# Rows of maxima laid by small DMAs instead of TensorE, and a ring of five banks in the last chunk of a cross-attention

## What was changed

For chunks 4 to 14 (BY_DMA) the two rows of `qparts` are written by SyncE's DMAs straight from a new tile `mcols` (128 partitions, high and low part, four blocks): for each block and part one copy of 128 pieces of four bytes, from one column into one row. The maxima of such a chunk are finished in two parts, blocks 0 to 2 and block 3, each with its own small reduction, its own split on GpSimd and its own wait on SyncE; TensorE waits for all eight copies at the first score of the chunk. `max_rows` and ScalarE's copy remain for chunks 0 to 3 and 15. `place_k` moves ahead, the place_q of chunk c+4 comes behind the rows of chunk c, and the loads of wV behind all of them.

In the last chunk the scores go round five banks (LAST): the three of EXP and the two halves of the double bank that took the sums before; the sums, the closing product and the transposes use the other double bank (OFF). The products with V come both sides at once, the closing product moves from step 8 to 12 and the transposes of the normed tile from step 20 to 24. Behind the loop, V is projected ahead of q and k, which wait for the exponentials that free their banks.

```diff
+BY_DMA = range(4, 15)
+def max_parts(c):
+    return (range(0, NBLK - 1), range(NBLK - 1, NBLK)) if c in BY_DMA else (range(0, NBLK),)
+def parts_to(c, part):
+    return sum(len(max_parts(i)) for i in range(c)) + part + 1
...
     for g in range(1, NCHUNK):
-        at.setdefault((g - 1, 30), []).append(("rows", g))
+        if g not in BY_DMA:
+            at.setdefault((g - 1, 30), []).append(("rows", g))
...
+LAST_RING = 5
+CLOSE_AT, MEAN_AT, PARTS_AT = 2, 13, 25
...
+        max_pair_of_sums = MAX_TURN["sums", NCHUNK - 2] % 2
+        LAST = [EXP[(EXP_TURN["s", NCHUNK - 1, 0] + i) % 3] for i in range(3)] + [
+            pairS[max_pair_of_sums][:, i * 512:(i + 1) * 512] for i in range(2)]
...
+            mcols = [xb(f"mcols{i}", [P, 2, NBLK], F32R) for i in range(2)]
...
+            def place_rows(c):
+                for part, blocks in enumerate(max_parts(c)):
+                    sp.wait_ge(mparts_ready, parts_to(c, part))
+                    for blk in blocks:
+                        at = c * CW + blk * P
+                        for n in range(2):
+                            sp.dma_start(qparts[32 + n:33 + n, at:at + P].bitcast(F32),
+                                         mcols[c % 2][:, n, blk:blk + 1].bitcast(F32)).then_inc(rows_in[c % 2], 16)
...
-            q_parts(1, 1)
-            for c in range(8, NCHUNK):
-                place_q(c)
             for s in range(2):
                 place_k(s)
+            q_parts(1, 1)
+            for c in BY_DMA:
+                place_rows(c)
+                if c + 4 < NCHUNK:
+                    place_q(c + 4)
...
+                for part, blocks in enumerate(max_parts(c)):
+                    of = slice(blocks.start, blocks.stop)
+                    pool.wait_ge(mneg_ready, parts_to(c, part))
+                    if c in BY_DMA:
+                        hi, lo = (mcols[c % 2][:, n, of] for n in range(2))
+                        least = mneg[:, c % 2, of]
+                        if c - 2 in BY_DMA:
+                            pool.wait_ge(rows_in[c % 2], 128 * ((c - 2 - BY_DMA[0]) // 2 + 1))
...
+            def last_bank(s):
+                if s < 3:
+                    return exp_bank(("s", NCHUNK - 1, s))
+                if s < LAST_RING:
+                    pe.wait_ge(max_free, MAX_TURN["sums", NCHUNK - 2])
+                else:
+                    have(("s", NCHUNK - 1, s - LAST_RING))
+                return LAST[s % LAST_RING]
...
-                    if s == SUMS_AT and g:
+                    if s == SUMS_AT and 0 < g < NCHUNK - 1:
                         sums(g - 1, max_bank(("sums", g - 1))).then_inc(max_filled, 1)
-                    if s == 2 and g == NCHUNK - 1:
-                        close_T(0)
-                    if s == 8 and g == NCHUNK - 1:
-                        close_product(0)
-                    if s == 20 and g == NCHUNK - 1:
-                        norm_batch_T(3, 0, OFF)
+                    if g == NCHUNK - 1:
+                        if s == CLOSE_AT:
+                            close_T(0)
+                        if s == SUMS_AT:
+                            sums(g - 1, OFF[:, 512:1024]).then_inc(max_filled, 1)
+                        if s == MEAN_AT - 1:
+                            pe.wait_ge(max_free, len(MAX_TURN))
+                            close_product(0)
+                        if s == PARTS_AT - 1:
+                            norm_batch_T(3, 0, OFF)
...
-                        here, there = exp_bank(("s", g, s)), exp_bank(("s", g, s + 1))
+                        here, there = last_bank(s), last_bank(s + 1)
...
-                    for side in (APART if g == NCHUNK - 1 else SIDES_AT[s // 4]).get(s % 4, ()):
+                    for side in (AT_ONCE if g == NCHUNK - 1 else SIDES_AT[s // 4]).get(s % 4, ()):
...
-            pe.wait_ge(max_free, len(MAX_TURN))
             pe.wait_ge(xl_done, 1)
+            values(("v", 0, 0), SB[0])
+            have(("s", G - 1, 28))
             rows_of(0, 0, PJ[0][:, first], first, q_ps)
+            have(("s", G - 1, 29))
             rows_of(0, 1, PJ[1][:, first], first, k_ps)
-            values(("v", 0, 0), SB[0])
...
-                if (blk, kp) == (NBLK - 1, NPAIR_K - 1):
-                    block_max(c, n)
+                if kp == NPAIR_K - 1:
+                    for part, blocks in enumerate(max_parts(c)):
+                        if blk == blocks[-1]:
+                            block_max(c, n, blocks)
```

More of the change, by code:

```diff
@@ L546, in placed @@
                     landed, n = ks_in[what[2] // 4], 24
+                elif what[0] == "rows":
+                    landed, n = rows_in[what[1] % 2], 8 * ((what[1] - BY_DMA[0]) // 2 + 1)
                 else:
@@ L965, in filled @@
                 act.wait_ge(exp_filled, n + 1)
+                if what[0] == "s" and what[1] == NCHUNK - 1:
+                    return LAST[what[2] % LAST_RING][:]
                 return EXP[n % 3][:]
```

33 lines of the change are left out of this document (18 added, 15 removed).

## The program it belongs to

```python
x = x + xattn(layernorm(x), ctx)      # 16 heads of 16, one shared K and V head, softmax over the context
x = x + attn(layernorm(x))            # 16 heads of 64, self-attention over the 256 tokens of a batch
x = x + ffn(layernorm(x))             # 16 experts, top 4 of 2 groups, and a shared expert

# xattn: c is the context twice over (mem and kv are the same tensor), so its softmax is that over ctx once
attn_prob = softmax(einsum('bhid,bjd->bhij', qh, k) / sqrt(16)); out = attn_prob @ v; return out @ w_concat
```

## Baseline

| | |
|---|---|
| median of 3 runs | 604.72 us (599.29 to 612.7) |
| profiled execution | 603.77 us, its span 602.0 us |
| TensorE busy | 558.3 us, 93% |
| VectorE busy | 464.7 us, 77% |
| ScalarE busy | 400.8 us, 67% |
| GpSimd busy | 121.9 us, 20% |
| granted TensorE clock | 0.99 of full speed |

### One profiled run, no edit

How to read it: one execution, slowest core, us unless ns; L and a number is a source line. 1 busy time by engine, 2 the same in 40 slices (tenths; PEclk the granted TensorE clock), 3 DMA queues, 4 the chain that set the end, 5 groups by cost and what they waited for, 6 DMA issues and landing times.

```text
span 602.0 us, 11657 instructions
## 1 busy us (share of the span) xinstructions
PE 558.3 (93%) x4488; PEld 301.6 (50%) x4488; DVE 464.7 (77%) x683; ACT 400.8 (67%) x814; POOL 121.9 (20%) x158
## 2 busy tenths in 40 slices
PE   2788999999999999999999999898999987989996
PEld 0353343344334433433443343356766765968885
DVE  5797997999999999999999994615445558695565
ACT  1326887888888888888888888753556553335441
POOL 5000000000000000000000000402366552177852
PEclk9989999999999999999999999998999999899999
DMA  8864200000122100000000000100050030032101
GB/s 314 216 121 127 79 25 25 25 26 26 34 52 69 44 1 1 1 2 2 1 2 2 1 1 1 36 2 17 19 175 28 10 105 2 1 97 88 50 5 35
DMA packets 19482, 28.09 MB, mean 47 GB/s; under 512 B 5570, under 2 KB 13316, under 8 KB 18404
## 3 DMA queue, kind: packets, MB, share of 16 engines
q1 hardware_dynamic: 19428, 27.35, 16.1%
HBM read 20.78 MB, written 0.52 MB: 35 GB/s over the span
## 4 chain that ended last, share of the span: by engine, by line
PE 73%; DVE 19%; ACT 3%; issue 3%; DMA 2%; SPq 0%; DVEq 0%
PE bank L658 23%; PE bank L669 19%; DVE mxp L1232 11%; PE pairS L747 5%; PE pairS L911 5%; PE bank L929 3%; PE pairS L797 3%; PE bank L824 2%; PE bank L911 2%; PE bank L810 2%; DMA ctx<-ctxT 2%; ACT Pb L1024 2%; PE bank L601 2%; PE pairS L677 1%; DVE Pb L1314 1%
## 5 line engine op out<-in xcount | busy, mean ns | idle before, releaser
L1232 DVE TENSOR_REDUCE mxp<-pairS 128x1 f32<-128x1024 f32 x256 | 308.2, 1222 | 20.3 <-PE pairS L652 19.2
L1024 ACT ACTIVATE Pb<-bank 128x512 f32<-128x512 f32 x512 | 278.2, 597 | 47.1 <-PE bank L658 23.8
L658 PE MATMUL bank<-qparts,kparts 64*128 64x512 f32 x512 | 184.2, 447 | 9.2 <-DVE mxp L1232 2.9
L652 PE MATMUL pairS<-kparts,qparts 64*128 64x512 f32 x512 | 183.5, 451 | 4.5 <-DVE mxp L1232 3.4
L669 PE MATMUL bank<-Pb,V 128*32 128x256 f32 x2048 | 160.3, 390 | 1.2 <-ACT accS L1010 1.2
L658 PEld LDWEIGHTS bank<-qparts,kparts 64*128 64x128 f32 x512 | 75.7, 184 | 109.1 <-ACT Pb L1024 59.9
L669 PEld LDWEIGHTS bank<-Pb,V 128*32 128x32 f32 x2048 | 42.0, 108 | 87.6 <-issue 47.2
L652 PEld LDWEIGHTS pairS<-kparts,qparts 64*128 64x128 f32 x512 | 75.4, 186 | 10.1 <-DVE mxp L1232 5.8
L466 POOL CAST mparts<-mneg 128x8 fp32r<-128x8 f32 x16 | 3.1, 196 | 350.3 <-DVE mneg L1240 350.3
L1303 DVE TENSOR_REDUCE smx<-pairS 128x2 f32<-128x512 f32 x32 | 21.8, 687 | 30.5 <-PE pairS L797 30.5
L481 POOL TENSOR_TENSOR Pb<-Pb,srd 128x512 f32<-128x512 f32 x32 | 33.3, 1039 | 56.5 <-DVE srd L1308 56.1
(11 more groups left out here) (187 smaller groups left out, 705.3 us busy)
## 6 DMA issues: line engine op xcount, KB each, us to landing
ctx<-ctxT SPq DMA_DIRECT2D x4, 2048.0 KB, 10.7
wU<-w_up SPq DMA_DIRECT2D x18, 256.0 KB, 2.9
wD<-w_down SPq DMA_DIRECT2D x18, 128.0 KB, 2.4
wA<-w_qk SPq DMA_DIRECT2D x8, 256.0 KB, 2.7
qparts<-qh SPq DMA_DIRECT2D x120, 16.0 KB, 1.8
wO<-w_out SPq DMA_DIRECT2D x8, 128.0 KB, 2.1
kparts<-kvh SPq DMA_DIRECT2D x32, 32.0 KB, 2.0
wV<-w_v SPq DMA_DIRECT2D x2, 512.0 KB, 4.5
```

Source lines behind the costliest of these rows:

```text
L652: last = mm(dst[:, i * 512:(i + 1) * 512], qparts[rows, at:at + P], kparts[c // NCH][rows, k:k + 512], start=True, stop=True)
L658: mm(dst[:], kparts[g // NCH][rows, s * P:(s + 1) * P], qparts[rows, g * CW:(g + 1) * CW], start=True, stop=True).then_inc(exp_filled, 1)
L1024: A(PT[:, s % 8, :], src, ACT.Exp, scale=1.0 / np.sqrt(XD)).then_inc(exp_free, 1)
L1232: nc.vector.reduce_max(mxp[:, c % 2 * NBLK + blk, kp:kp + 1], pairS[n % 2][:], AX).then_inc(max_free, 1)
```

## A guess before measuring

TensorE was taken to set the pace, with VectorE close behind. From 603.77 us, 5.4 (rows of maxima) and 4.1 (last chunk) came off: 594.3 us profiled, 595 as median, range 590.5 to 601.

## Timing with the edit

The kernel now needs 1.0% less time.

| | before | changed |
|---|---|---|
| median, us | 604.08 (599.29 to 612.7, 20 runs) | 597.82 (594.06 to 602.61, 20 runs) |
| profiled execution, its span | 603.77, 602.0 | 597.63, 595.8 |
| granted TensorE clock | 0.990 | 0.986 |
| TensorE, VectorE, ScalarE busy, us | 558.3, 464.7, 400.8 | 553.5, 461.9, 394.1 |

The ratio is 0.9895 [0.9872, 0.9917]: 6.3 us or 1.05% faster, within 2%, where 595.0 us and 9.5 us less were forecast.

A forecast was written before the change was run, and what follows sets the result against it.

The forecast's parts named there:

- within 2%: Whole kernel: time changes by less than 2% (12.1 us), chance 0.82.
- the signs that it names: Profile after: chunks of 20.56 us, no first score waiting for DMA, landing near 1.8 us, last chunk 19 us, among others.
- TensorE sets the pace, 0.49 us per chunk on the path: Chunks 4 to 14: four identity products removed from TensorE save 0.49 us per chunk, 5.4 us in all.
- The last pieces: Chunk boundary: block 3's last copy lands 1.8 us after issue, 0.87 us ahead of the next chunk's first score.
- The rival of one engine: Row copies: one engine carries all 128 pieces, up to 6.4 us more per copy, 616 us in all; chance 0.06.
- The step that failed: First scores: slow 3.1 us copies, 0.4 us late in one chunk in four, cost 1.2 us at most, left in range.
- The second small reduction: VectorE, per chunk: 0.17 us added, delaying one reduction by 0.1 us, hidden; 1.1 us in all if not.
- The rival of VectorE as bound: Regular chunks: VectorE needs 20.8 us instead of 20.56, so 597.8 us in all; chance 0.08.
- The last chunk: First score to first projection takes 19.0 us instead of 23.14, a gain of 4.1 us.
- ScalarE's 0.49 us per exponential: Last chunk: ScalarE that has its inputs starts an exponential every 0.49 us.
- the closing's cover: End of last chunk: low part of V and xl are ready ahead of 19.0 us, by 1.6 us at least.
- The sum: Whole kernel: 603.77 less 5.4 and 4.1 gives 594.3 us profiled, 595 us as median.

The follow-up runs named there:

- last_ring3: Changed kernel, but the last chunk's scores go round three banks instead of five: 601.16 us, ratio 0.9933 to the kernel before.
- pad_pe: Changed kernel with 32 small unneeded transposes added at TensorE's start, to shift the instruction packets: 598.18 us, ratio 0.9894 to the kernel before.
- run 9: The same run as pad_pe, 32 unneeded transposes added to the changed kernel: 598.18 us, ratio 0.9894 to the kernel before.
- runs 3: Changed kernel, but all eight copies of a chunk wait for the reduction of block 3: 657.72 us, ratio 1.0873 to the kernel before.
- run 10: Changed kernel, but parts cut behind block 0, so six copies wait for block 3's reduction: 635.25 us, ratio 1.0513 to the kernel before.
- run 8: Changed kernel with block 3's low part for chunks 4 to 14 issued by ScalarE, and chunk 15 by DMA: 595.52 us, ratio 0.9816 to before.

## Afterwards

### Why the prediction was right, and where not

The direction, "within 2%" and the range were right, and the forecast was 2.8 us too low by the medians, 3.3 us by the profiled executions (597.63 for 594.3). Of the signs that it names, one came true in part: two of eleven first scores waited for the copies. By its steps:

- *TensorE sets the pace, 0.49 us per chunk on the path.* Right: 21.04 to 20.55 us in eight of ten chunks; chunk 3, whose end holds the first of them, lost 0.50 us. 11 x 0.49 = 5.4 us stands.
- *The last pieces.* Landing was taken as 1.8 us from the earlier trace rows and is 2.0; the way from the reduction to the issue was 0.1 us shorter, which is the 0.1 us that no row gave for SyncE's seeing it. So the spare time is 0.8 us instead of 0.87. The rival of one engine fell with the 2.0 us. The rule of the Trainium skill that 128 pieces are spread over sixteen engines (page "DMA: Bandwidth & Descriptors", section "Why a DMA increments its semaphore by 16 and not by 1") fits the trace: a copy is 144 packets, and nine of them are held back by one packet of instructions, as many as eight pieces and one more for the semaphore. The step that failed: "If it met one chunk in four it would cost 3 x 0.4 = 1.2 us at most, which I leave in the range". It met two in eleven and cost 0.84 + 0.42 = 1.26 us. That 1.26 us is so near to 1.2 is luck, since two chunks lost 0.84 and 0.42 us where three at 0.4 us were laid out; and it belonged in the sum and not in the range: the 3.1 us of the earlier trace rows was a sign of something that comes back all over the program. In the trace of the kernel before, all nine of the 48 copies of kvh and kvl that took over 2.25 us had a packet of instructions beside them.
- *VectorE.* The second small reduction stayed hidden, as costed. The rival of VectorE as bound asked for 20.8 us per chunk and fell, with 33% of the chain on L1293 notwithstanding.
- *The last chunk.* 19.31 us against 19.0, a gain of 3.8 us instead of 4.1. ScalarE's 0.49 us per exponential held to the end (0.48), and the closing's cover too. VectorE:

```profile
384.60 0.69 DVE L1271 TENSOR_TENSOR xl<-pairS,xh 128x512 fp32r<-128x512 f32 x1
```

and GpSimd:

```profile
383.02 5.10 POOL L518 TENSOR_TENSOR wVl<-wV,wVh 128x1024 fp32r<-128x1024 f32 x2 [10.01 <-DVE wVh L1265]
```

The half of wVl that the V projection needs is done at 385.79 us (the first of the two instructions) and xl at 385.29 us, for a use at 387.46 us: 1.67 and 2.2 us of cover, where 1.6 were worked out.
- *The sum.* Up to the last exponential 5.4 - 1.26 + 3.6 = 7.7 us arrive (3.6 by the exponentials, 23.26 to 19.68), of the 7.8 us read there. The rest of the miss lies behind it, 1.6 us of span lost to longer stretches at 1.2 GHz. The sum had no term for them. By the ends of last_ring3 and pad_pe they belong to this execution. Over many runs a small share is open: at equal clock the two kernels differ by 8.0 us, 1.5 us less than the 9.5 us of the sum, which is what the late copies (1.26 us) and the last chunk (0.3 us) took. The mean clock is 0.9834 over the 20 changed runs and 0.9854 over 45 of before (those of the three later sets; the 20 beside the changed kernel have none on record), worth 0.9 us by the slope. Single runs of either kernel differ by more (0.975 to 0.997 before, 0.973 to 0.994 after), so whether the change lowers the clock is not shown.

### What to carry to other kernels

A small copy that lands with less than about 1.7 us to spare (3.7 us at the slowest, 2.0 at the median) is safe only by its median: in the sum, give it the slowest landing of a like copy, as often as instruction packets come round, and check by a harmless shift of the instruction count whether a wait belongs to the change or to the program's layout. If such a copy is on the path of a busy TensorE, split the work ahead of it so that only what depends on the last result is issued last; six late copies instead of two cost 37 us here, 23 us of them waits and the rest the clock. And a chain that changes its engine without a change of the period names a tie, not a bound.

### What the runs showed of the hardware

- The delay by packets of instructions, 16 KB each and mostly 0.9 to 1.6 us long: copies of 2.0 us took 3.3 and 3.7 us beside them (profile after), because nine of their 144 packets, one engine's share, went only when the packet of instructions had ended. With these packets 2.3 and 2.5 us earlier in the chunks no last copy was late (run 9). Of 1016 copies none took over 2.25 us without a packet of instructions on the queues.
- The granted clock was at half behind waits of 1.70 to 4.08 us, in 21 of the 22 cases of runs 3 and 10, for 3.4 or 6.8 us each, and at full speed behind those of 0.81 us (profile after) and 1.69 us (run 10).
- A copy of 128 pieces of four bytes costs ScalarE 0.48 us to issue and lands after 2.2 us, SyncE 0.60 and 2.0 us; two of them in a row held ScalarE's sequencer for 1.44 us and left the engine idle for 0.90 us (run 8).
